# Row maxima in pairs on two 64-row halves of TensorE, beside the value products of an attention kernel

## The chip, the cores and the metric

The kernel runs on the 8 cores of one Trainium2 chip; each core computes one of the 8 images and they exchange nothing. The metric is the device time of the slowest core in microseconds. The kernel before takes 555.29 us (median of 3 runs, 554.67 to 555.89).

## The reference

Two attention layers follow each other on an image of 512 channels by 1024 pixels. Each layer does a group norm, a projection to q, k and v for 8 heads of 64 channels, softmax attention, an output projection and a residual. Cut to what matters, layer 0 is

```python
x_norm = _group_norm(x, norm_w, norm_b)
qkv = einsum('bchw,oc->bohw', x_norm, qkv_w) + qkv_b
attn = softmax(einsum('bhdi,bhdj->bhij', q * hd ** -0.5, k), axis=-1)
out = einsum('bhij,bhdj->bhdi', attn, v)
return x + einsum('bchw,oc->bohw', out, proj_w) + proj_b
```

and layer 1 is the same with other weights.

## The kernel before, in words

The 1024 keys stand in 8 tiles of 128, the 1024 queries in two halves of 512. A head is 8 steps, one for each key tile. In a step TensorE makes the scores of one key tile against both halves of the queries (two matmuls per half: L1081 over 128 rows, L1086 over 65 rows), into one of three score banks of PSUM; ScalarE takes the exponential out of the bank (L649). At every odd step TensorE makes the value products (L1096) of the two tiles before, in one group of four plain float32 products. Each of them shows as two matmuls in the trace, so that a group is a block of 8; half of them write PSUM rows 0 to 63 and half rows 64 to 127, and they run two at a time.

q and k are held as a high and a low part: `q_hh` has the high part twice (rows 0 to 63 and 64 to 127), `k_lh` has the low part of k in rows 0 to 63 and its high part in rows 64 to 127, `k_h1` has the high part in rows 0 to 63 and a row of ones.

The exponential needs a bound for each query, so while head h runs, TensorE also makes q times k for head h+1 with the queries on the partitions ("max" items, L994): per query tile one product of each half of the keys, 16 per head. Each fills one of three work banks W0, W1, W2 (bank3 to bank5), taken in turn, and VectorE reduces it to one column (`mx`, L714, "a maximum" below). After 8 of them VectorE joins the two halves (`mcol`, L722), and TensorE turns the columns into a row ("mrow", L1000), which ScalarE writes into row 64 of `q_lm`. The first scores of head h+1 wait for that row. Work banks are also taken by the q and k projections of the next pair of heads, by the sums of the probabilities ("den", L1012) and by the mrow items. Since three banks go round, an item that fills a bank waits for the one three items before it to be read.

Where these items stand is written by hand in `EVEN_STEPS` and `ODD_STEPS`: a string for each step, with four places separated by commas: ahead of the first half's scores, between the halves, behind the second half's scores, and at the end, behind the value products. M is a max item, Q and K projections, D a den, R an mrow. VectorE takes its work in the same order, with additions to `sum_dve` (L836), reciprocals (L843) and the normalizing of the head before (`o_nat`, L857) at fixed places: `ADD_AT`, `ADD_2_AT`, `RECIP_AT`, `NORMALIZE_AT` name a step and how many items of VectorE in that step come first. GpSimd adds the other probability tiles to `sum_pool` (L530) and splits weights (`w_lo`, L492). Heads 0 to 6 carry max items; the first head's own come from another table, `MIX`, in the start of each layer.

Of the kernel before, what the change touches and what calls it, by code (L numbers as in the profile page):

```python
# [24 lines left out]
HEADS, D = 8, 64  # L25
P = 128
# [39 lines left out]
def max_pair(head, tile):  # L66
    return [("max", head, tile * HALVES + n) for n in range(HALVES)]
# [55 lines left out]

EVEN_STEPS = ["MM,,,", "MM,,MM,", "D,MM,,", ",,MM,", ",MM,,", ",MM,,MM", ",,,R", ",,R,"]
ODD_STEPS = [",,,QQ", ",D,KK,", ",,MM,", ",,MM,", "MM,,,MM", ",,MM,R", ",MM,,MM", ",,MM,R"]
LAST_STEPS = [",,,", ",,,", ",,,", ",,,", ",D,,", ",,,", ",,,", ",,,"]


def head_slots():
    heads = []
    for h in range(HEADS):
        nxt, pair = h + 1, (h + 1) // 2
        queues = {"Q": [("q", pair, n) for n in range(HALVES)], "K": [("k", pair, n) for n in range(HALVES)],
                  "M": [i for t in range(JT) for i in max_pair(nxt, t)], "R": [("mrow", nxt, n) for n in range(HALVES)]}
        heads.append([])
        for step in LAST_STEPS if h == LAST else ODD_STEPS if h % 2 else EVEN_STEPS:
            slots = []
            for slot in step.split(","):  # L140
                items = []
                for kind in slot:
                    if kind == "D":
                        items += [("den", h - 1, 0)] if h else []
                    else:
                        items.append(queues[kind].pop(0))
                slots.append(items)
            heads[-1].append(slots)
        assert h == LAST or not (queues["M"] or queues["R"])
    return heads  # L150


SLOTS_OF = head_slots()
HEAD_ITEMS = [i for head in SLOTS_OF for step in head for slot in step for i in slot]

# [96 lines left out]
def upto(what, layer, item):  # L252

    return sum(len(o) for o in ORDER[what][:layer]) + ORDER[what][layer].index(item) + 1


def adds_upto(who, layer, head, tile):

    per_layer = sum(len(t) for t in TILES[who])
    return layer * per_layer + sum(len(t) for t in TILES[who][:head]) + TILES[who][head].index(tile) + 1  # L260
# [8 lines left out]
def build(nc, x, weights, params, y):  # L269
    ctx = ExitStack()  # L270

    def sb(name, shape, dt=F32):
        return ctx.enter_context(nc.sbuf_tensor(name, shape, dt))

    def sem(name):
        return ctx.enter_context(nc.semaphore(name))

    with ctx:
# [9 lines left out]
        q_hh = [sb(f"q_hh{i}", [P, T], F32R) for i in range(3)]  # L288
        q_lm = [sb(f"q_lm{i}", [D + 1, T], F32R) for i in range(3)]
        k_lh = [sb(f"k_lh{i}", [P, T], F32R) for i in range(3)]  # L290
        k_h1 = [sb(f"k_h1{i}", [D + 1, T], F32R) for i in range(3)]
# [38 lines left out]
        filled_act, filled_dve = sem("filled_for_act"), sem("filled_for_dve")  # L330
# [43 lines left out]
        def half_of(n):  # L374
            return slice(n * NH, (n + 1) * NH)

        def rows_of(half):
            return slice(half * D, (half + 1) * D)
# [540 lines left out]
        def _(pe):  # L919
            mm = nc.tensor.matmul  # L920
# [16 lines left out]
            def split(layer, chunk, n=HALVES - 1):  # L937

                pe.wait_ge(w_split, HALVES * (layer * CHUNKS + chunk) + n + 1)

            def claim_for(layer, item, place):
                kind = item[0]
                if kind in "qk":
                    claim(place, dve_drained, upto("dve", layer, ("lo", item, 1)))
                elif for_dve(item):
                    claim(place, dve_drained, upto("dve", layer, item))
                else:
                    claim(place, act_drained, upto("act", layer, item))

            def project(layer, item, place, kts):  # L950

                kind, a, n = item
                out = bank[place][:, :]
                for k in kts:
                    if kind == "v":
                        wh, wl = w_tiles(layer, WV0 if k < 2 else WV1)
                        tok = slice(a * P, (a + 1) * P)
                        done = three(out, (wh[:, k % 2, :], wl[:, k % 2, :]), (h_hi[:, k, tok], h_lo[:, k, tok]),
                                     k == 0, k == KT - 1, flip=True)
                    else:  # L960
                        wh, wl = w_tiles(layer, QK_CHUNK[a])
                        cols = slice(0, P) if kind == "q" else slice(P, 2 * P)
                        done = three(out, (wh[:, k, cols], wl[:, k, cols]), (h_hi[:, k, half_of(n)], h_lo[:, k, half_of(n)]),
                                     k == 0, k == KT - 1)
                    if k == KT - 1:
                        done.then_inc(filled_act, 1)

            def fill(layer, item, place):
                kind, a, n = item
                claim_for(layer, item, place)  # L970
                out = bank[place]
                if kind in ("q", "k", "v"):
                    if (kind, n) == ("q", 0):
                        split(layer, QK_CHUNK[a])
                    for k in range(KT):
                        if (kind, a) == ("v", 0):
                            split(layer, WV0 if k < 2 else WV1, k % 2)
                        project(layer, item, place, [k])
                elif kind == "max":

                    s = STACK[a]
                    t, half = divmod(n, HALVES)
                    part = a % 2

                    if n == 0:
                        for kk in (("q", a // 2, 0), ("k", a // 2, 0)):
                            pe.wait_ge(hi_copied, upto("copy", layer, ("copy", kk, part)))
                        pe.wait_ge(dve_drained, upto("dve", layer, ("lo", ("k", a // 2, 0), part)))
                    elif n == 1:
                        pe.wait_ge(hi_copied, upto("copy", layer, ("copy", ("k", a // 2, 1), part)))  # L990
                        pe.wait_ge(dve_drained, upto("dve", layer, ("lo", ("k", a // 2, 1), part)))
                    elif n == JT:
                        pe.wait_ge(hi_copied, upto("copy", layer, ("copy", ("q", a // 2, 1), part)))
                    mm(out[:, :], q_hh[s][:, t * P:(t + 1) * P], k_lh[s][:, half_of(half)],  # L994
                       start=True, stop=True).then_inc(filled_dve, 1)
                elif kind == "mrow":

                    pe.wait_ge(maxima_made, HALVES * (layer * HEADS + a) + n + 1)
                    for t in range(JT // HALVES):
                        done = mm(out[0:1, t * P:(t + 1) * P], mcol[:, n * 4 + t:n * 4 + t + 1], ident_r[:, :], start=True, stop=True)  # L1000
                    done.then_inc(filled_act, 1)
                elif a >= SPREAD:

                    pe.wait_ge(adds_pool, adds_upto("pool", layer, a, JT - 1))
                    for half in range(HALVES):
                        done = mm(out[rows_of(half), :], ones[:, :], sum_pool[:, half_of(half)], start=True, stop=True)
                    done.then_inc(filled_dve, 1)
                else:

                    pe.wait_ge(adds_pool, adds_upto("pool", layer, a, JT - 1))  # L1010
                    for c in range(QUARTERS):
                        done = mm(out[c * QP:(c + 1) * QP, 0:QN], ones[:, 0:QP], sum_pool[:, c * QN:(c + 1) * QN], start=True, stop=True)  # L1012
                    done.then_inc(filled_act, 1)
# [44 lines left out]
            def start(layer):  # L1058
                if layer == 0:
                    for kt in range(2):  # L1060
                        group_mean(layer, kt)
                        group_var(layer, kt)
                for kt in range(KT):
                    for n in range(HALVES):
                        for i, item in enumerate(part_items(layer, n)):
                            averages(layer, GROUPS_AT[layer].get((kt, n, i), []))
                            summed_item(layer, kt, item, i == 0 and n == 0)
                for item, place in mixed(layer):
                    fill(layer, item, place)
# [147 lines left out]
```

## Time and profile before

| | |
|---|---|
| median of 3 runs | 555.29 us |
| profiled execution | 554.37 us |
| its span, slowest core (core 7) | 552.6 us |
| spans of the 8 cores | 550.7 to 552.6 us |
| granted TensorE clock, all cores | 0.996 to 1.000 of 2.4 GHz |
| VectorE busy | 397.7 us |
| ScalarE busy | 298.7 us |
| GpSimd busy | 260.8 us |

Busy time says how much of the span an engine had something in work. A matmul's end is modelled, and neighbours overlap; what a matmul costs is read from the distance between two starts.

### The profile page before, as it was taken

The numbers are of one execution on the slowest core, as the hardware profiler recorded it, in microseconds if no ns is written. First come the engines' busy times: TensorE is split into PE (matmuls) and PEld (weight loads), VectorE is DVE, ScalarE is ACT, GpSimd is POOL, SyncE is SP. The second block draws the span as 40 slices with busy tenths as digits, with TensorE's granted clock in tenths as the row PEclk, the third lists the DMA queues.
The fourth block names the chain that finished last, engine by engine and source line by source line (L and its number), as shares of the span: only waits on it lengthen the run. The fifth ranks groups of instructions, "written<-read, shape, count | busy, mean of one in ns | idle before, by whom it ended". The sixth has DMA issues, their size and how long they took to land.

```text
span 552.6 us, 6549 instructions; the slowest of 8 cores (550.7 to 552.6 us)
## 1 busy us (share of the span) xinstructions
PE 526.1 (95%) x2320; PEld 331.1 (60%) x2320; DVE 397.7 (72%) x567; ACT 298.7 (54%) x517; POOL 260.8 (47%) x148
## 2 busy tenths in 40 slices
PE   1889999999999999999999899999999999999997
PEld 1568757555655565554778675755575556555466
DVE  5756764877688768859784667388768876885773
ACT  2343567655854594474144845764586558546410
POOL 5640092759087809382053007456817790848000
PEclk9999999999999999999999999999999999999999
DMA  7120010100010100021010001010001000000004
GB/s 229 39 78 0 0 40 1 58 1 19 0 59 1 57 7 13 1 95 39 2 38 1 0 1 38 1 59 1 20 1 57 1 20 1 20 1 20 0 0 153
DMA packets 8960, 16.18 MB, mean 29 GB/s; under 512 B 2144, under 2 KB 5216, under 8 KB 8928
## 3 DMA queue, kind: packets, MB, share of 16 engines
q1 hardware_dynamic: 8640, 15.47, 9.1%
q8 instruction: 19, 0.31, 0.2%
q10 hardware_dynamic: 288, 0.29, 0.2%
q14 instruction: 13, 0.11, 0.1%
HBM read 10.51 MB, written 2.10 MB: 23 GB/s over the span
## 4 chain that ended last, share of the span: by engine, by line
PE 84%; DVE 9%; issue 3%; ACT 2%; POOL 1%; DMA 1%; POOLq 0%; ACTq 0%
PE bank L934 29%; PE bank L1096 20%; PE bank L1081 11%; PE bank L994 10%; PE bank L1086 10%; DVE mx L714 3%; DVE o_nat L857 1%; PE bank L1000 1%; PE bank L1012 1%; DVE gain L758 1%; DMA x_res<-x 1%; DVE shift L761 1%; DVE mcol L722 1%; POOL h_lo L504 1%; ACT h_hi L567 1%
## 5 line engine op out<-in xcount | busy, mean ns | idle before, releaser
L714 DVE TENSOR_REDUCE mx<-bank 128x1 f32<-128x512 f32 x256 | 164.3, 684 | 52.1 <-PE bank L994 47.9
L649 ACT ACTIVATE probs<-bank 128x512 f32<-128x512 f32 x256 | 143.5, 598 | 93.2 <-PE bank L1086 87.4
L530 POOL TENSOR_TENSOR sum_pool<-sum_pool,probs 128x1024 f32<-128x1024 f32 x68 | 161.8, 2379 | 7.3 <-ACT probs L649 2.5
L1096 PE MATMUL bank<-probs,v_sb 128*64 128x512 f32 x512 | 124.4, 605 | 0.0
L530 POOL TENSOR_TENSOR sum_pool<-sum_dve,probs 128x1024 f32<-128x1024 f32 x14 | 33.2, 2370 | 188.7 <-ACT probs L649 173.6
L1081 PE MATMUL bank<-q_hh,k_lh 128*128 128x512 f32 x256 | 107.3, 419 | 0.0
L1086 PE MATMUL bank<-q_lm,k_h 65*128 65x512 f32 x256 | 101.8, 398 | 0.0
L994 PE MATMUL bank<-k_lh,q_hh 128*128 128x512 f32 x256 | 84.2, 409 | 4.2 <-DVE mx L714 1.7
L1081 PEld LDWEIGHTS bank<-q_hh,k_lh 128*128 128x128 f32 x256 | 48.4, 189 | 40.5 <-issue 18.7
L934 PE MATMUL bank<-h_hi,w_hi 128*128 128x512 f32 x160 | 65.6, 410 | 1.8 <-DVE h_lo L776 1.8
L1096 PEld LDWEIGHTS bank<-probs,v_sb 128*64 128x64 f32 x512 | 30.9, 136 | 57.7 <-issue 30.3
L994 PEld LDWEIGHTS bank<-k_lh,q_hh 128*128 128x128 f32 x256 | 46.9, 190 | 29.8 <-DVE mx L714 16.6
L934 PE MATMUL bank<-h_hi,w_lo 128*128 128x512 f32 x160 | 64.3, 402 | 0.0
L934 PE MATMUL bank<-h_lo,w_hi 128*128 128x512 f32 x160 | 64.1, 401 | 0.0
L492 POOL TENSOR_TENSOR w_lo<-w_stage,w_hi 128x512 fp32r<-128x512 f32 x32 | 43.1, 1364 | 33.6 <-ACT w_hi L554 33.6
L1086 PEld LDWEIGHTS bank<-q_lm,k_h 65*128 65x128 f32 x256 | 48.6, 190 | 8.9 <-issue 0.6
L706 DVE SCALAR_TENSOR_TENSOR q_lm<-bank,par,q_hh 64x512 fp32r<-64x512 f32 x32 | 23.8, 748 | 31.4 <-ACT q_hh L579 30.9
L934 PEld LDWEIGHTS bank<-h_hi,w_hi 128*128 128x128 f32 x160 | 31.3, 195 | 8.7 <-DVE h_lo L776 2.2
L607 ACT ACTIVATE q_lm<-bank 1x512 fp32r<-1x512 f32 x32 | 18.7, 585 | 31.2 <-PE bank L1000 30.9
L934 PEld LDWEIGHTS bank<-h_lo,w_hi 128*128 128x128 f32 x160 | 31.1, 194 | 7.0
L934 PEld LDWEIGHTS bank<-h_hi,w_lo 128*128 128x128 f32 x160 | 31.3, 195 | 6.2
L836 DVE TENSOR_TENSOR sum_dve<-probs 128x1024 f32<-128x1024 f32 x16 | 19.9, 1242 | 19.3 <-ACT probs L649 19.3
(72 smaller groups left out, 587.1 us busy)
## 6 DMA issues: line engine op xcount, KB each, us to landing
w_stage<-weights SPq DMA_DIRECT2D x16, 512.0 KB, 3.4
recips<-dens SPq DMA_DIRECT2D x96, 32.0 KB, 1.9
y<-x_res SPq DMA_DIRECT2D x8, 256.0 KB, 2.7
x_res<-x SPq DMA_DIRECT2D x3, 512.0 KB, 9.7
x_res<-x ACTq DMA_DIRECT2D x1, 256.0 KB, 5.8
x_res<-x SPq DMA_DIRECT2D x1, 256.0 KB, 5.6
par<-params ACTq DMA_DIRECT2D x1, 28.0 KB, 7.2
```

The costliest lines, as they stand in the source:

```text
L492: gp.tensor_tensor(w_lo[:, slot, half_of(n)], w_stage[chunk % STAGES][:, half_of(n)], w_hi[:, slot, half_of(n)].bitcast(F32), ALU.subtract ...
L530: gp.tensor_tensor(sum_pool[:, :], (sum_dve if first else sum_pool)[:, :], probs_of(layer, h, tile)[:, :], ALU.add).then_inc(adds_pool, 1)
L607: sc.activation(q_lm[STACK[a]][D:D + 1, half_of(n)], ps[0:1, :], ACT.Copy, scale=-1.0).then_inc(act_drained, 1)
L649: sc.activation(probs_of(layer, h, j)[:, half_of(n)], bank[SCORE_BANKS[g % 3]][:, :], ACT.Exp, scale=SCALE).then_inc(exps_done, 1)
L706: v.scalar_tensor_tensor(out=out, in0=ps[rows, :], scalar=bias, in1=hi.bitcast(F32), op0=ALU.add, op1=ALU.subtract).then_inc(dve_drained, 1)
L714: v.reduce_max(mx[:, t, n:n + 1], ps[:, :], axis=AX.X).then_inc(dve_drained, 1)
L836: v.tensor_tensor(sum_dve[:, :], so_far[:, :], probs_of(layer, h, tile)[:, :], ALU.add).then_inc(adds_dve, 1)
L934: done = mm(out, a, b, start=(first and i == 0), stop=(last and i == 2))
L994: mm(out[:, :], q_hh[s][:, t * P:(t + 1) * P], k_lh[s][:, half_of(half)], start=True, stop=True).then_inc(filled_dve, 1)
L1081: mm(out, k_lh[s][:, keys], q_hh[s][:, half], start=True, stop=False)
L1086: mm(out, k_h1[s][:, keys], q_lm[s][:, half], start=False, stop=True).then_inc(scores_made, 1)
L1096: done = mm(o_ps[h % 2][rows_of(half), :], v_sb[:, j, h * D:(h + 1) * D], probs_of(layer, h, j)[:, half_of(half)], start=(j == 0), stop=(j ...
```

## The change

Eleven of the sixteen pairs of max items per two heads (six while an even head runs, five while an odd one runs) are marked P. A P pair is made from the high part of k alone: the first half of the keys on rows 0 to 63 (`k_h1`), the second half on rows 64 to 127 (`k_lh`), each against the high part of q in the same rows. P pairs stand in the places just ahead of and just behind a group of value products. The number of max items, their banks in turn and the number of VectorE's maxima stay. The low part of k is left out of the bound of these rows.

```diff
-EVEN_STEPS = ["MM,,,", "MM,,MM,", "D,MM,,", ",,MM,", ",MM,,", ",MM,,MM", ",,,R", ",,R,"]
-ODD_STEPS = [",,,QQ", ",D,KK,", ",,MM,", ",,MM,", "MM,,,MM", ",,MM,R", ",MM,,MM", ",,MM,R"]
+EVEN_STEPS = ["MM,,,", ",,PP,PP", "D,,,", ",,PP,PP", ",MM,,", ",,PP,PP", ",,,R", ",,R,"]
+ODD_STEPS = [",,,QQ", ",D,KK,", ",,MM,", ",,PP,PP", ",MM,,", ",,PP,PP", "R,MM,,", ",,PP,R"]
+ROW_PAIRS = set()
...
+                    elif kind == "P":
+                        items.append(queues["M"].pop(0))
+                        ROW_PAIRS.add(items[-1])
...
-                    mm(out[:, :], q_hh[s][:, t * P:(t + 1) * P], k_lh[s][:, half_of(half)],
-                       start=True, stop=True).then_inc(filled_dve, 1)
+                    if item in ROW_PAIRS:
+                        rows = rows_of(half)
+                        keys = k_h1[s][0:D, :] if half == 0 else k_lh[s][D:P, :]
+                        mm(out[:, :], q_hh[s][rows, t * P:(t + 1) * P], keys[:, half_of(half)], start=True, stop=True).then_inc(filled_dve, 1)
+                    else:
+                        mm(out[:, :], q_hh[s][:, t * P:(t + 1) * P], k_lh[s][:, half_of(half)],
+                           start=True, stop=True).then_inc(filled_dve, 1)
```

TensorE in head 1 of layer 0, an odd head, around the value products of step 5, before (bank3 to bank5 are the work banks, bank7 collects the head's output, `mcol` into a bank is an mrow):

```order
L994 MATMUL bank4<-k_lh0,q_hh0 128x512
L994 MATMUL bank5<-k_lh0,q_hh0 128x512
L1096 MATMUL bank7<-probs1,v_sb 64x512 x2
L1096 MATMUL bank7<-probs2,v_sb 64x512 x2
L1000 MATMUL bank3<-ident_r,mcol 1x128 x4
L1081 MATMUL bank1<-q_hh2,k_lh2 128x512
L1086 MATMUL bank1<-q_lm2,k_h12 128x512
L994 MATMUL bank4<-k_lh0,q_hh0 128x512
L994 MATMUL bank5<-k_lh0,q_hh0 128x512
```

and now:

```order
L1003 MATMUL bank4<-k_h10,q_hh0 128x512
L1003 MATMUL bank5<-k_lh0,q_hh0 128x512
L1107 MATMUL bank7<-probs1,v_sb 64x512 x2
L1107 MATMUL bank7<-probs2,v_sb 64x512 x2
L1003 MATMUL bank3<-k_h10,q_hh0 128x512
L1003 MATMUL bank4<-k_lh0,q_hh0 128x512
L1011 MATMUL bank5<-ident_r,mcol 1x128 x4
L1092 MATMUL bank1<-q_hh2,k_lh2 128x512
L1097 MATMUL bank1<-q_lm2,k_h12 128x512
L1005 MATMUL bank3<-k_lh0,q_hh0 128x512
```

A pair now stands between the value products and the mrow; its second product takes bank4 again, which the pair ahead of the value products filled, and the mrow takes bank5.

TensorE in head 2 of layer 0, an even head, around the value products of step 1, now (bank0 to bank2 are score banks, `ones` is the den):

```order
L1003 MATMUL bank4<-k_h11,q_hh1 128x512
L1003 MATMUL bank5<-k_lh1,q_hh1 128x512
L1107 MATMUL bank7<-probs0,v_sb 64x512 x2
L1107 MATMUL bank6<-probs1,v_sb 64x512 x2
L1003 MATMUL bank3<-k_h11,q_hh1 128x512
L1003 MATMUL bank4<-k_lh1,q_hh1 128x512
L1023 MATMUL bank5<-sum_pool,ones 32x256 x4
L1092 MATMUL bank0<-q_hh1,k_lh1 128x512
```

and before:

```order
L994 MATMUL bank3<-k_lh1,q_hh1 128x512
L994 MATMUL bank4<-k_lh1,q_hh1 128x512
L1096 MATMUL bank7<-probs0,v_sb 64x512 x2
L1096 MATMUL bank6<-probs1,v_sb 64x512 x2
L1012 MATMUL bank5<-sum_pool,ones 32x256 x4
L1081 MATMUL bank0<-q_hh1,k_lh1 128x512
```

The third and fourth product of step 1 stood together ahead of the value products; now the second pair stands behind them, while VectorE's addition to `sum_dve` still comes between its third and fourth maximum of that step.

VectorE in head 6 of layer 0, around the second addition to `sum_dve`, before:

```order
L714 TENSOR_REDUCE mx<-bank4 128x1
L722 TENSOR_TENSOR mcol<-mx 128x4
L836 TENSOR_TENSOR sum_dve<-sum_dve,probs0 128x1024
L714 TENSOR_REDUCE mx<-bank5 128x1
L714 TENSOR_REDUCE mx<-bank3 128x1
L843 RECIPROCAL dens<-dens 128x128
```

and now:

```order
L842 TENSOR_TENSOR sum_dve<-sum_dve,probs0 128x1024
L720 TENSOR_REDUCE mx<-bank3 128x1
L720 TENSOR_REDUCE mx<-bank4 128x1
L728 TENSOR_TENSOR mcol<-mx 128x4
L720 TENSOR_REDUCE mx<-bank5 128x1
L720 TENSOR_REDUCE mx<-bank3 128x1
L849 RECIPROCAL dens<-dens 128x128
```

The addition, after which GpSimd may begin its own sum, comes ahead of the seventh and eighth maximum and of the first `mcol` instead of behind them.

## Rows read from the trace of the kernel before

**Rows 1.** The page, busy time, share and instructions of TensorE

```profile
PE 526.1 (95%) x2320; PEld 331.1 (60%) x2320; DVE 397.7 (72%) x567; ACT 298.7 (54%) x517; POOL 260.8 (47%) x148
```

**Rows 2.** The page, costliest groups: busy us, mean ns, idle before and releaser

```profile
L714 DVE TENSOR_REDUCE mx<-bank 128x1 f32<-128x512 f32 x256 | 164.3, 684 | 52.1 <-PE bank L994 47.9
...
L530 POOL TENSOR_TENSOR sum_pool<-sum_pool,probs 128x1024 f32<-128x1024 f32 x68 | 161.8, 2379 | 7.3 <-ACT probs L649 2.5
...
L994 PE MATMUL bank<-k_lh,q_hh 128*128 128x512 f32 x256 | 84.2, 409 | 4.2 <-DVE mx L714 1.7
```

**Rows 3.** Timeline of TensorE (start us, length us, count): around one value block

```profile
207.53 0.64 PE L994 MATMUL bank<-k_lh,q_hh 128*128 128x512 f32 x2
208.10 1.94 PE L1096 MATMUL bank<-probs,v_sb 128*64 128x512 f32 x8
209.97 0.73 PE L994 MATMUL bank<-k_lh,q_hh 128*128 128x512 f32 x2
210.53 0.40 PE L1081 MATMUL bank<-q_hh,k_lh 128*128 128x512 f32 x1
```

**Rows 4.** The same from inside that block: from its second, then its last pair

```profile
208.58 1.46 PE L1096 MATMUL bank<-probs,v_sb 128*64 128x512 f32 x6
...
209.44 0.60 PE L1096 MATMUL bank<-probs,v_sb 128*64 128x512 f32 x2
```

**Rows 5.** Timeline of TensorE's weight loads: four column tiles, two loads each

```profile
173.48 0.16 PEld L1012 LDWEIGHTS bank<-sum_pool,ones 128*32 128x32 f32 x8 [0.81 <-issue]
174.05 0.19 PEld L1081 LDWEIGHTS bank<-q_hh,k_lh 128*128 128x128 f32 x1 [0.41 <-issue]
```

**Rows 6.** Timeline of VectorE behind the value block of rows 3

```profile
210.50 2.69 DVE L714 TENSOR_REDUCE mx<-bank 128x1 f32<-128x512 f32 x4 [1.24 <-PE bank L994]
```

**Rows 7.** Timeline of TensorE in head 1 (odd), steps 5 to 7

```profile
106.20 1.94 PE L1096 MATMUL bank<-probs,v_sb 128*64 128x512 f32 x8
...
109.28 1.10 PE L994 MATMUL bank<-k_lh,q_hh 128*128 128x512 f32 x2 [0.28 <-DVE mx L714]
110.21 0.40 PE L1081 MATMUL bank<-q_hh,k_lh 128*128 128x512 f32 x1
...
112.64 1.94 PE L1096 MATMUL bank<-probs,v_sb 128*64 128x512 f32 x8
114.66 0.40 PE L1000 MATMUL bank<-ident_r,mcol 128*1 128x128 f32 x4
```

**Rows 8.** Timeline of VectorE in the same stretch

```profile
103.26 2.69 DVE L714 TENSOR_REDUCE mx<-bank 128x1 f32<-128x512 f32 x4 [1.24 <-PE bank L994]
105.99 1.19 DVE L722 TENSOR_TENSOR mcol<-mx 128x4 fp32r<-128x4 f32 x1
107.11 1.40 DVE L857 TENSOR_TENSOR o_nat<-bank,recips 64x512 f32<-64x512 f32 x2
108.53 5.27 DVE L714 TENSOR_REDUCE mx<-bank 128x1 f32<-128x512 f32 x8
113.84 0.68 DVE L722 TENSOR_TENSOR mcol<-mx 128x4 fp32r<-128x4 f32 x1
```

**Rows 9.** Timeline of GpSimd under the two mcol of rows 8

```profile
104.76 2.40 POOL L530 TENSOR_TENSOR sum_pool<-sum_pool,probs 128x1024 f32<-128x1024 f32 x1
...
112.14 2.36 POOL L530 TENSOR_TENSOR sum_pool<-sum_pool,probs 128x1024 f32<-128x1024 f32 x1
```

**Rows 10.** Timeline of ScalarE: the second exponential of step 6, head 1

```profile
110.88 0.60 ACT L649 ACTIVATE probs<-bank 128x512 f32<-128x512 f32 x1 [1.17 <-PE bank L1086]
```

**Rows 11.** Timeline of VectorE in head 2 (even)

```profile
118.82 1.22 DVE L836 TENSOR_TENSOR sum_dve<-probs 128x1024 f32<-128x1024 f32 x1
...
123.11 0.16 DVE L722 TENSOR_TENSOR mcol<-mx 128x4 fp32r<-128x4 f32 x1
...
127.27 0.94 DVE L843 RECIPROCAL dens<-dens 128x128 f32<-128x128 f32 x1
128.13 1.82 DVE L714 TENSOR_REDUCE mx<-bank 128x1 f32<-128x512 f32 x3
```

**Rows 12.** Timeline of GpSimd in head 6

```profile
231.74 2.37 POOL L530 TENSOR_TENSOR sum_pool<-sum_dve,probs 128x1024 f32<-128x1024 f32 x1 [7.54 <-DVE sum_dve L836]
```

**Rows 13.** Timeline of TensorE in head 4: the second mrow

```profile
187.23 0.40 PE L1000 MATMUL bank<-ident_r,mcol 128*1 128x128 f32 x4 [0.53 <-DVE mcol L722]
```

## The prediction

> **What bounds the kernel now.** I read the page's busy times first: TensorE has something in work for 95% of the span [rows 1]. The costliest groups come next: the max products of L994 were idle only 4.2 us in all before their starts, 1.7 us of it for VectorE's maxima [rows 2]. So TensorE's chain of starts sets the end, and less work there could pay. But VectorE is second: 256 maxima of 0.684 us [rows 2] and its other work crowd into the heads, and each maximum sets a work bank free. The timelines therefore matter more than the shares. They show three prices.
>
> The plain step: ten matmuls start between 110.21 and the block at 112.64, 2.43 us. The last takes the 0.33 of the way into a block (below), the other nine 0.233 each [rows 7].
>
> A change of tile shape: the last max product ahead of the block starts at 207.53 + 0.24 = 207.77, the block at 208.10: 0.33 instead of 0.23, so 0.10 lost on the way in. The block's first pair takes 0.48 (208.10 to 208.58), a later one 0.43 (two distances from 208.58 to 209.44): 0.05 for weights that nothing hides [rows 3, 4]. Out of the block: 209.44 to 209.97 is 0.53 instead of 0.43, 0.10 lost, and the two products behind take 0.56 instead of 0.47, again 0.10 [rows 3, 4]. So a change costs 0.10 for emptying the array and 0.05 (64 columns) or 0.10 (128 columns) for the first weights: about 0.35 a round trip.
>
> The `mcol` rule: VectorE's tiny `mcol` takes 0.16 us alone [rows 11], but 1.19 and 0.68 in head 1 [rows 8]. Both times it ends when GpSimd's addition does: 105.99 + 1.19 = 107.18 against 104.76 + 2.40 = 107.16, and 113.84 + 0.68 = 114.52 against 112.14 + 2.36 = 114.50 [rows 8, 9]. An `mcol` begun under an addition lasts until that addition ends, and up to 2.4 us can be lost so. The second mrow waits for it.
>
> **The change on TensorE.** 39 pairs per layer (24 in heads 0, 2, 4, 6; 15 in heads 1, 3, 5), 78 in all. Before, a pair costs 2 x 0.233 = 0.466. Now two products can run side by side, 0.233, but each pair stands between two shapes: it adds one change, 0.10 + 0.10 for 128-column weights. That is 0.43, a saving of 0.04 a pair and 78 x 0.04 = 3.1 us. No row shows row halves. From below, a change that cost nothing would leave 0.233, 18 us saved; from above, products that follow each other after two unhidden loads cost 0.466 + 0.10 + 0.20 = 0.77, 24 us lost. I take 0.43, since rows of column tiles are nearest: eight weight loads of four tiles stand within 0.16 us, so loads and products of different tiles do go together [rows 5].
>
> The Trainium skill (TensorEngine Tiling (Array Packing), Key Properties) says that changing the tiling mode, not only the tile, drains TensorE. It speaks against this change, and the 0.10 us on each side of the block agree. The same skill (TensorE: Matmul & The Clock Gate, Measured speedup vs the span model) prices packed tiles at one matmul and about 4 ns for each further one; an estimate by it gives a pair of 0.24 us before any change of mode, near the 0.233 taken above. No trace here shows row tiles.
>
> **The change on VectorE, odd heads.** I walk head 1 on the old clock. The value block of step 5 is at 106.07 instead of 106.20 (three pairs saved 0.04 each). Before it VectorE has the same maxima as before; then `mcol`, held to 107.18 by GpSimd, and `o_nat`; so the maxima of the pair ahead of the block begin at 108.53 and 109.14 as before [rows 8]. TensorE leaves the block at 106.07 + 1.87 = 107.94. Its next item used to be the mrow; it is now a pair, whose second product needs the bank whose maximum runs 108.53 to 109.22. It starts at 109.28 instead of 108.03: 1.25 us lost. The mrow needs the other bank, at 109.88: 0.17 lost behind the pair. Mrow and two score matmuls take about 0.76; the plain pair of step 6 begins at 110.64, and its second product waits for the maximum that ends at 111.10: 0.29 lost. A product behind a wait takes 0.1 more, as its weights come late too. Waits: 1.9 us. They replace the old ones in front of the two products at 109.28, due at 106.20 + 1.87 + 0.76 = 108.83 (0.45) and taking 0.93 instead of 0.47 (0.46) [rows 7]: 0.9. From 111.16, one product of 0.34, six matmuls of 0.233 and the change give a pair at 113.0 and the block at 113.42, against 112.64.
>
> Then the maxima of that pair: in rows 6 a maximum starts 0.53 after a product begun behind a change (209.97, 210.50) [rows 3, 6]; 113.53 + 1.29 = 114.82 issues `mcol`. GpSimd's addition of step 6 needs the exponentials of step 6; the second one began 0.67 after its scores at 110.21 [rows 7, 10]. Those scores now start at 111.50, so it runs 112.17 to 112.77; GpSimd starts at 112.9 and ends at 115.3. `mcol` ends there, and the mrow starts 0.15 later as now (114.66 against 114.52) [rows 7, 8], at 115.45 instead of 114.66. **+0.8 us an odd head, six of them: +4.8 us.**
>
> **Even heads.** Clock zero at the first pair behind the block of step 1. Maxima from 0.53 to 1.22, then the addition of 1.22 [rows 11], which still comes ahead of the fourth maximum: 1.2 to 2.45, that maximum to 3.15; its product now stands behind the block and not ahead of it. TensorE: pair 0.43, den 0.57 (173.48 to 174.05) [rows 5], eight score matmuls 1.97, change 0.10: the next pair at 3.07 needs that bank, 0.15 lost. The pair behind the second block comes at 5.5, its maxima at 6.03 and 6.64; behind them the first reciprocal, which stood in idle time before; 0.86 later (127.27 to 128.13) [rows 11] the maximum of the plain pair runs 8.1 to 8.8. The pair ahead of the third block, at 8.45, needs its bank: 0.35 lost, and 0.05 at the plain pair. Waits 0.55, saving 6 x 0.04 = 0.24: +0.3 in head 2, less 0.2 in layer 1, where the second mrow waited already (+0.1). Head 0 has no reciprocals and no den: 0. In head 4 the second mrow already waits, TensorE idle for 0.53, for a `mcol` [rows 13]; the added wait hides there, and GpSimd, which follows the earlier exponentials of step 2, runs a little earlier: -0.2.
>
> Head 6: the second `sum_dve` addition comes ahead of two maxima and `mcol`. GpSimd starts its sum right behind it (231.74) [rows 12]: at 4.5 on the clock, to 6.9. The first `mcol`, formerly ahead of it, is issued at 5.75 and held to 6.9. Maxima due at 6.03 slip by 0.85, and the plain pair with them: 0.85 + 0.15 + 0.3 - 0.25 = +1.05.
>
> **Sum.** Odd 4.8; head 2 +0.3 and +0.1; head 4 -0.4; head 6 +2.1; head 0 nothing: +6.9 us. The start of a layer, head 7 and the output projection are unchanged. 554.4 + 6.9 = 561.3 for an execution like the profiled one, whose time lies 0.9 under the median: **562.2 us**.
>
> **Rivals.** (1) The pairs' saving arrives. For it: TensorE is the bound, and idle time before max products is small. Against it: the banks above. If banks never decide, 555.3 - 3.1 = 552.2; if row halves also change shape for nothing, 555.3 - 18.2 = 537. The odd heads limit both, since their stall hangs on VectorE's clock, not on what a pair costs. Chance 0.16. (2) Slower by more, by one mechanism: the second `mcol` of each head misses the gap between two additions and is held through the next, 2.4 us [rows 2]. It decides when `mcol` is issued after the addition of step 6 has begun in even heads, or that of step 7 in odd ones. My walk has it 0.5 us clear in odd heads (114.8 against 115.4), and about as much in even ones. There the mrow comes 0.7 after `mcol`, so a miss costs 1.7. In heads 2, 4 and 6 of both layers: 562.2 + 6 x 1.7 = 572. Chance 0.12. (3) Pairs do not run side by side: each costs 0.2 to 0.33 more, 16 to 26 us, of which the waits cover perhaps a third: 562.2 + 13 = 575, taken at 0.25 us a pair. Against: rows 5. Chance 0.10. (4) The walk overstates the waits and they equal the saving: 555. Chance 0.10. Forecast: 0.52.
>
> **Numbers.** A run of this kernel can tell about 0.2% (1.1 us) from no change. Faster 0.16, same 0.11, slower 0.73. Range 554 to 571: it leaves out most of rival 1, which lies below, and the upper part of 2 and 3. The forecast alone: 559 to 566.
>
> **What would show it.** Two row-half products starting some 10 ns apart, and 0.43 us from a pair's start to the next shape (more: rival 3; under 0.3: the change of shape is cheap). In odd heads the second product of the pair behind the block of step 5 waits about 1.2 us for a maximum, and the mrow a little; the second `mcol` ends with GpSimd's addition, near 0.8 us later than now. In head 6 the first `mcol` takes over 1 us instead of 0.16. The prediction is wrong if L1003 shows no idle time released by maxima, or if odd heads are not longer.

## The result, and the profile after

The changed kernel takes 566.9 us (median of 4 runs, 565.34 to 567.62) against 555.53 us for the kernel before in the same comparison: a ratio of 1.0203, 95% interval 1.0178 to 1.0229. It is slower by about 2%, 11.4 us. The forecast was 562.2 us (+6.9 us), with a range of 554 to 571; 566.9 lies inside the range and just above the 559 to 566 given for the forecast alone. In some executions, of the kernel before too, the cores of one die or of both ran at a lower clock throughout and took some per cent longer; these are left out of all ratios and counts of cores below.

The first lines of the page of the changed kernel, for its slowest core (core 0), stand against [rows 1] and [rows 2]:

```profile
span 564.8 us, 6549 instructions; the slowest of 8 cores (558.5 to 564.8 us)
PE 534.6 (95%) x2320; PEld 316.7 (56%) x2320; DVE 392.2 (69%) x567; ACT 296.8 (53%) x517; POOL 259.5 (46%) x148
...
L720 DVE TENSOR_REDUCE mx<-bank 128x1 f32<-128x512 f32 x256 | 162.9, 681 | 64.9 <-PE bank L1003 44.6
...
L1003 PE MATMUL bank<-k_lh,q_hh 64*128 64x512 f32 x78 | 39.3, 504 | 3.9 <-DVE mx L720 3.9
L1003 PEld LDWEIGHTS bank<-k_h,q_hh 64*128 64x128 f32 x78 | 14.5, 185 | 45.3 <-DVE mx L720 26.9
```

TensorE is still busy for 95% of a span that has grown by 12 us, so the share alone says nothing of the loss. The weight loads of the first halves stood idle 45.3 us ahead of their starts, 26.9 us of it ended by VectorE's maxima. That points to VectorE but does not size the loss, as the products themselves show only 3.9 us idle; the loss is read from the distances between starts, below. The list of the cores shows something that the kernel before did not have, where all spans lay within 2 us:

```profile
core 0: 564.8 us, clock 0.985
...
core 4: 558.5 us, clock 1.000
...
core 6: 563.3 us, clock 0.990
```

Core 4 ran at full clock throughout and took 558.5 us, 6.1 us more than core 4 of the kernel before (552.4 us). Core 0 took another 6.3 us. The loss has two parts, one on every core and one that falls on some cores.

**The part on every core.** This is TensorE on core 4 in head 1, the stretch of [rows 7], from the pair ahead of the value block of step 5:

```profile
105.01 0.49 PE L1003 MATMUL bank<-k_h,q_hh 64*128 64x512 f32 x1
105.02 0.50 PE L1003 MATMUL bank<-k_lh,q_hh 64*128 64x512 f32 x1
105.45 1.94 PE L1107 MATMUL bank<-probs,v_sb 128*64 128x512 f32 x8
107.31 0.49 PE L1003 MATMUL bank<-k_h,q_hh 64*128 64x512 f32 x1
108.47 0.49 PE L1003 MATMUL bank<-k_lh,q_hh 64*128 64x512 f32 x1 [0.67 <-DVE mx L720]
109.07 0.40 PE L1011 MATMUL bank<-ident_r,mcol 128*1 128x128 f32 x4
109.30 0.45 PE L1092 MATMUL bank<-q_hh,k_lh 128*128 128x512 f32 x1
...
109.82 0.94 PE L1005 MATMUL bank<-k_lh,q_hh 128*128 128x512 f32 x2
```

The two halves of a pair start within 0.01 us of each other, and the next shape follows 0.43 to 0.44 us after the pair (105.01 to 105.45): exactly the price taken for a pair. The pair behind the block is torn apart: its first half starts at 107.31, its second at 108.47, 1.16 us later. GpSimd's addition, then VectorE at the same time, against [rows 8]:

```profile
103.98 2.37 POOL L536 TENSOR_TENSOR sum_pool<-sum_pool,probs 128x1024 f32<-128x1024 f32 x1
```

```profile
104.95 1.42 DVE L728 TENSOR_TENSOR mcol<-mx 128x4 fp32r<-128x4 f32 x1
106.30 1.40 DVE L863 TENSOR_TENSOR o_nat<-bank,recips 64x512 f32<-64x512 f32 x2
107.73 3.81 DVE L720 TENSOR_REDUCE mx<-bank 128x1 f32<-128x512 f32 x6
112.64 1.29 DVE L720 TENSOR_REDUCE mx<-bank 128x1 f32<-128x512 f32 x2 [1.10 <-PE bank L1003]
113.96 0.43 DVE L728 TENSOR_TENSOR mcol<-mx 128x4 fp32r<-128x4 f32 x1
```

The maximum that frees the bank runs 107.73 to 108.42, behind the two `o_nat` and an `mcol` that is held until GpSimd's addition ends (106.37 against 106.35), and the product starts at 108.47.

**The part on some cores.** This is TensorE on core 0 in head 3, at the same place:

```profile
163.12 0.50 PE L1003 MATMUL bank<-k_lh,q_hh 64*128 64x512 f32 x1 [0.65 <-DVE mx L720]
...
165.40 0.63 PE L1092 MATMUL bank<-q_hh,k_lh 128*128 128x512 f32 x1
165.83 0.63 PE L1097 MATMUL bank<-q_lm,k_h 65*128 65x512 f32 x1
166.26 0.63 PE L1092 MATMUL bank<-q_hh,k_lh 128*128 128x512 f32 x1
...
168.82 3.43 PE L1107 MATMUL bank<-probs,v_sb 128*64 128x512 f32 x8
```

and the windows of that stretch (busy us and count of TensorE, weight loads, VectorE, ScalarE, GpSimd; then the granted clock):

```profile
160.00:165.00 5.00, 4.22 (x20) 1.62 (x18) 4.87 (x8) 1.28 (x3) 4.84 (x3) 1.00 0.24 92
165.00:172.00 7.00, 7.00 (x17) 3.03 (x17) 4.35 (x5) 2.16 (x4) 5.57 (x3) 0.51 0.00 1
172.00:180.00 8.00, 8.00 (x43) 4.19 (x42) 4.75 (x8) 4.34 (x9) 1.29 (x2) 1.00 0.00 0
```

Score matmuls start 0.43 us apart instead of 0.233, and a value block lasts 3.43 us instead of 1.94. For about 7 us the granted clock is 0.51, the lower of the two levels, 1.2 GHz. It begins 1.9 us after the long wait ended. On core 0 this happens in heads 3 and 5 of the first layer, and each time head and all come out 3.0 us longer than the same head on core 4. Four more cores have it once each: 1 and 7 in head 1, 2 and 6 in head 3. In the kernel before no core has it in any head. Outside the heads it is nothing new: in every version some cores also run at the lower level for 3.4 to 6.8 us in the start of layer 0 (in the kernel before, cores 0 and 5), and core 0 has one such stretch here.

To see where time went, the length of a head is taken as the distance between the starts of the second mrow (L1000, now L1011) of that head and of the one before it, on a core at full clock. Against core 4 of the kernel before, in us:

| | head 0 | 1 | 2 | 3 | 4 | 5 | 6 | both layers |
|---|---|---|---|---|---|---|---|---|
| forecast, layer 0 (in layer 1 head 2 +0.1) | 0 | +0.8 | +0.3 | +0.8 | -0.2 | +0.8 | +1.05 | +6.9 |
| changed, layer 0 | -0.07 | +0.64 | +0.28 | +0.63 | +0.18 | +0.66 | +0.94 | |
| changed, layer 1 | +0.03 | +0.65 | +0.25 | +0.64 | +0.05 | +0.66 | +0.94 | +6.5 |

### The profile page after: what moved, and what is told of

Its sections match the earlier page's. It is cut to its first block, busy times and chain, and to the rows that moved or that the text cites. A ratio compares the mean times of both kernels' runs of the same rounds, so it can differ in the third digit from the quotient of the medians.

```text
span 564.8 us, 6549 instructions; the slowest of 8 cores (558.5 to 564.8 us)
## 1 busy us (share of the span) xinstructions
PE 534.6 (95%) x2320; PEld 316.7 (56%) x2320; DVE 392.2 (69%) x567; ACT 296.8 (53%) x517; POOL 259.5 (46%) x148
## 4 chain that ended last, share of the span: by engine, by line
PE 79%; DVE 13%; issue 3%; ACT 2%; DMA 1%; POOL 1%; SPq 0%; DVEq 0%; POOLq 0%
PE bank L940 28%; PE bank L1107 18%; PE bank L1092 11%; PE bank L1097 9%; DVE mx L720 6%; PE bank L1003 5%; PE bank L1005 4%; DMA w_stage<-weights 1%; DVE o_nat L863 1%; PE bank L1011 1%; DVE mcol L728 1%; PE bank L1023 1%; DVE gain L764 1%; POOL h_lo L510 1%; DVE sum_dve L842 1%
## 5 line engine op out<-in xcount | busy, mean ns | idle before, releaser
L655 ACT ACTIVATE probs<-bank 128x512 f32<-128x512 f32 x256 | 141.4, 599 | 91.5 <-PE bank L1097 82.4
L1107 PE MATMUL bank<-probs,v_sb 128*64 128x512 f32 x512 | 127.6, 619 | 0.0
L1092 PE MATMUL bank<-q_hh,k_lh 128*128 128x512 f32 x256 | 111.4, 435 | 0.0
L1097 PE MATMUL bank<-q_lm,k_h 65*128 65x512 f32 x256 | 103.0, 402 | 0.0
L498 POOL TENSOR_TENSOR w_lo<-w_stage,w_hi 128x512 fp32r<-128x512 f32 x32 | 41.9, 1326 | 38.0 <-ACT w_hi L560 38.0
L1003 PE MATMUL bank<-k_lh,q_hh 64*128 64x512 f32 x78 | 39.3, 504 | 3.9 <-DVE mx L720 3.9
L1003 PEld LDWEIGHTS bank<-k_h,q_hh 64*128 64x128 f32 x78 | 14.5, 185 | 45.3 <-DVE mx L720 26.9
L1005 PE MATMUL bank<-k_lh,q_hh 128*128 128x512 f32 x100 | 35.6, 424 | 4.2 <-DVE mx L720 1.9
L1003 PE MATMUL bank<-k_h,q_hh 64*128 64x512 f32 x78 | 39.4, 505 | 0.0
```

Of the source, the lines that this page charges most:

```text
L498: gp.tensor_tensor(w_lo[:, slot, half_of(n)], w_stage[chunk % STAGES][:, half_of(n)], w_hi[:, slot, half_of(n)].bitcast(F32), ALU.subtract ...
L655: sc.activation(probs_of(layer, h, j)[:, half_of(n)], bank[SCORE_BANKS[g % 3]][:, :], ACT.Exp, scale=SCALE).then_inc(exps_done, 1)
L1003: mm(out[:, :], q_hh[s][rows, t * P:(t + 1) * P], keys[:, half_of(half)], start=True, stop=True).then_inc(filled_dve, 1)
L1092: mm(out, k_lh[s][:, keys], q_hh[s][:, half], start=True, stop=False)
L1097: mm(out, k_h1[s][:, keys], q_lm[s][:, half], start=False, stop=True).then_inc(scores_made, 1)
L1107: done = mm(o_ps[h % 2][rows_of(half), :], v_sb[:, j, h * D:(h + 1) * D], probs_of(layer, h, j)[:, half_of(half)], start=(j == 0), stop=(j ...
```

## The experiments

The theory after the result: (A) the loss on every core comes from the order, by banks that stand behind VectorE's queue and by `mcol` held under GpSimd's additions; (A1) the clock falls where the long wait and row halves meet. The rivals: (B) row halves alone make the clock fall, (C) row halves are dear and the order is harmless. All time ratios below are against the kernel before, run beside each.

**The order alone.** In the step tables every `PP` became `MM`.

```diff
-EVEN_STEPS = ["MM,,,", ",,PP,PP", "D,,,", ",,PP,PP", ",MM,,", ",,PP,PP", ",,,R", ",,R,"]
+EVEN_STEPS = ["MM,,,", ",,MM,MM", "D,,,", ",,MM,MM", ",MM,,", ",,MM,MM", ",,,R", ",,R,"]
```

(and the same in `ODD_STEPS`)

> The changed order of max items, but every product on all 128 rows as before (no row halves). Theory A (the loss is the order: VectorE's queue holds banks back): each pair costs 0.466 us again instead of 0.43, so +0.04 x 78 = +3 us on a core at full clock against the changed kernel, less what the waits hide: full-clock cores at 560 to 562 us; odd heads +0.65 to +0.8 us each against the kernel before, head 6 +0.9 or more. On the clock, theory A says that the fall to 1.2 GHz follows the wait of 1.15 us in odd heads, so some cores still show it and the slowest core is at 565 to 570. Rival B (the row halves themselves are what the clock answers to): no fall in the heads, slowest core at 560 to 563. Rival C (row halves are dear, the order is harmless): 555 to 557.

Measured: 565.45 us, ratio 1.0181 (1.0163 to 1.0200). The two cores at full clock took 560.6 and 561.5 us. Odd heads are +0.66 to +0.71 us, even heads +0.1 to +0.2, +0.5 to +0.6, +0.4 to +0.5 and +1.2 to +1.3 (heads 0, 2, 4, 6). The order alone costs 8.9 us in the heads, more than the changed kernel's 6.5: row halves do save, and rival C is out. The long wait is there (core 0, head 1):

```profile
107.28 0.50 PE L1005 MATMUL bank<-k_lh,q_hh 128*128 128x512 f32 x1
108.37 0.49 PE L1005 MATMUL bank<-k_lh,q_hh 128*128 128x512 f32 x1 [0.59 <-DVE mx L720]
```

But the clock did not fall in any head of the profiled execution. Over four timed executions not one of 32 cores had a mean clock below 0.992; of the changed kernel's 32, 16 had. (A mean below 0.992 takes more than 9 us at the lower level, so more than one stretch of 6.8; it shows how often the clock falls, and can miss a core with a single fall.) So the wait alone is not enough, against what theory A said of the clock. On cores 3 and 4 head 0 of layer 0 came out 1.65 us longer than on the others: its second `mcol` was held for 2.37 us. That is the mechanism of rival 2 of the prediction, at the price of 1.7 us that it named.

**Row halves alone, in the old order.** P was put only where a pair already touched a value block (48 pairs).

```diff
-EVEN_STEPS = ["MM,,,", "MM,,MM,", "D,MM,,", ",,MM,", ",MM,,", ",MM,,MM", ",,,R", ",,R,"]
-ODD_STEPS = [",,,QQ", ",D,KK,", ",,MM,", ",,MM,", "MM,,,MM", ",,MM,R", ",MM,,MM", ",,MM,R"]
+EVEN_STEPS = ["MM,,,", "MM,,PP,", "D,MM,,", ",,PP,", ",MM,,", ",MM,,PP", ",,,R", ",,R,"]
+ODD_STEPS = [",,,QQ", ",D,KK,", ",,MM,", ",,PP,", "PP,,,MM", ",,PP,R", ",MM,,MM", ",,PP,R"]
```

> The order of the kernel before, with row halves only for the pairs that already stand next to a value block (three per even head, four per odd head, 48 in all). No wait is added. Theory A: each pair saves 0.04 us, 48 x 0.04 = 1.9 us: 553 to 554.5 us, and no clock fall in the heads beyond the kernel before. Rival B: the clock falls on some cores in some head and the slowest core is at 557 or more. Rival C: 555.5 or more, with pairs that cost over 0.47 us.

Measured: 555.64 us, ratio 0.9995 (0.9983 to 1.0006): no change, where 1 to 2.5 us had been expected. Head 0 gave back 0.11 to 0.16 us, where 3 x 0.04 was due, but odd heads only 0.00 to 0.06 instead of 0.16: there the second mrow waits for GpSimd's addition, whose time row halves do not move. All heads together came out 0.8 to 1.0 us shorter on every core, about half of the 1.9 us of 48 pairs. The time of the slowest core does not show it, as the start of layer 0 varied by more than 4 us between cores. No head had a fall and no core a clock below 0.992 (0 of 64), so rival B is out as well.

**The normalizing one step later in odd heads**, in the changed kernel.

```diff
-NORMALIZE_AT = (5, 4)
+NORMALIZE_AT = (5, 5)
```

> The changed kernel, with the normalizing of the head before moved one step later in odd heads, behind the maxima of step 5, so that no 1.4 us of o_nat stands ahead of the maxima which free the banks. Theory A: the 1.15 us wait of the pair behind the block of step 5 goes (under 0.2 us left), each odd head is back near its length before (0 to +0.2 instead of +0.65; the second mrow still waits for the GpSimd addition), full-clock cores 554.5 to 555.5. If the clock falls because of that wait, it no longer falls in odd heads and the slowest core is at 555 to 557. Rival B (row halves make the clock fall): cores still fall to 1.2 GHz in heads, 3 us each time, slowest core 559 to 562.

Measured: 558.34 us, ratio 1.0047 (1.0031 to 1.0062). TensorE and VectorE on core 2 in head 1:

```profile
105.08 1.94 PE L1107 MATMUL bank<-probs,v_sb 128*64 128x512 f32 x8
106.95 0.50 PE L1003 MATMUL bank<-k_h,q_hh 64*128 64x512 f32 x1
106.95 0.49 PE L1003 MATMUL bank<-k_lh,q_hh 64*128 64x512 f32 x1
107.38 0.40 PE L1011 MATMUL bank<-ident_r,mcol 128*1 128x128 f32 x4
```

```profile
104.58 1.42 DVE L728 TENSOR_TENSOR mcol<-mx 128x4 fp32r<-128x4 f32 x1
105.92 1.27 DVE L720 TENSOR_REDUCE mx<-bank 128x1 f32<-128x512 f32 x2
```

The maxima now follow `mcol` directly, and the pair starts whole: the 1.16 us are gone, and odd heads are at -0.04 to -0.01 us. Full-clock cores took 554.5 and 554.6 us as expected; the median is 1.3 us above the expected band. The slowest cores of the profiled execution (556.4 us) lost 1.5 us more than core 4 of the kernel before in the start of layer 0, where their clock was low for 3.4 us. The clock fell in no head (0 of 32 below 0.992), although all 78 pairs are row halves.

**VectorE's other work set into idle time**, beside the above.

```diff
-ADD_AT = ((1, 3), (1, 0))
-RECIP_AT = ({(4, 0): [0], (4, 1): [1]}, {(1, 1): [0, 1]})
-ADD_2_AT = (3, 0)
+ADD_AT = ((1, 2), (1, 0))
+RECIP_AT = ({(3, 2): [0], (4, 1): [1]}, {(1, 1): [0, 1]})
+ADD_2_AT = (3, 2)
```

> As the one before, and in even heads VectorE's work is set into its idle time: the first addition to sum_dve ahead of the third maximum of step 1, the first reciprocal behind the maxima of step 3, the second addition in head 6 behind its first mcol. Theory A: the waits of 0.15 and 0.35 us in even heads and the 0.85 us in head 6 go; even heads save 0.2 us each against the kernel before instead of losing 0 to 0.94; odd heads 0 to +0.2: full-clock cores 551 to 553, the median 552.5 to 555 us, faster than before by up to 0.5%. Rival B: clock falls in heads, 556 to 560.

Measured: 560.89 us, ratio 1.0098 (1.0079 to 1.0117), a miss: slower than without these moves. Odd heads stayed at 0.0, but heads 2, 4 and 6 became +0.3 to +0.4, +0.7 to +0.8 and +1.2 to +1.3 us. VectorE on core 1 in head 4, then in head 6:

```profile
178.06 1.63 DVE L728 TENSOR_TENSOR mcol<-mx 128x4 fp32r<-128x4 f32 x1
179.61 0.94 DVE L849 RECIPROCAL dens<-dens 128x128 f32<-128x128 f32 x1
180.47 1.81 DVE L720 TENSOR_REDUCE mx<-bank 128x1 f32<-128x512 f32 x3
...
232.80 0.16 DVE L728 TENSOR_TENSOR mcol<-mx 128x4 fp32r<-128x4 f32 x1
232.88 1.23 DVE L842 TENSOR_TENSOR sum_dve<-sum_dve,probs 128x1024 f32<-128x1024 f32 x1
234.02 0.95 DVE L849 RECIPROCAL dens<-dens 128x128 f32<-128x128 f32 x1
234.88 1.22 DVE L720 TENSOR_REDUCE mx<-bank 128x1 f32<-128x512 f32 x2
```

In head 4 the time taken for idle is the time in which `mcol` is held, 1.63 us here; the reciprocal behind it then stands in front of the next maxima, and the banks come free later still. In head 6 the move did free the first `mcol` (0.16 us instead of 1.23), but the addition and the reciprocal now stand together between it and the maxima, about 2 us, and TensorE's plain pair waits for those. The three moves were made in one run, so their shares are not known apart.

**Where row halves and the long wait meet.** Two halves of the changed kernel: full products in odd heads alone, and full products in even heads alone.

```diff
-ODD_STEPS = [",,,QQ", ",D,KK,", ",,MM,", ",,PP,PP", ",MM,,", ",,PP,PP", "R,MM,,", ",,PP,R"]
+ODD_STEPS = [",,,QQ", ",D,KK,", ",,MM,", ",,MM,MM", ",MM,,", ",,MM,MM", "R,MM,,", ",,MM,R"]
```

> The changed kernel, with full 128-row products in the pairs of odd heads (where the wait of 1.15 us stands) and row halves in even heads alone. Theory A1 (the clock falls only where the long wait and row halves stand within a few us of each other): no fall in odd heads, odd heads still +0.65 us each by the wait, full-clock cores 558.5 to 559, the slowest core no more than 2 us above them, median 561 to 563 instead of 567. Rival A2 (row halves anywhere suffice): falls in even heads too, median 565 or more.

> The changed kernel, with full products in even heads and row halves in odd heads alone. Even heads as in the run with the order alone (+0.2, +0.6, +0.4, +1.25 us for heads 0, 2, 4, 6 of a layer), odd heads +0.65: full-clock cores 560 to 561. Theory A1: falls of 3 us each in odd heads on some cores, as in the changed kernel, so a slowest core of 565 to 568 and a median of 567 to 570. Rival A2 with even heads as the place: no more falls than before, 563 to 565.

Measured with full products in odd heads: 562.72 us, ratio 1.0121 (1.0103 to 1.0139); odd heads +0.65 to +0.70 us, even heads as in the changed kernel, no fall in any head of the profiled execution and 0 of 24 cores below a clock of 0.992. With full products in even heads: 570.91 us, ratio 1.0265 (1.0247 to 1.0284), slower than the changed kernel itself; 9 of 24 cores below 0.992, and the profiled execution has three falls, all in odd heads. The slowest core there, two of them (heads 1 and 5 of layer 1), in the list of cores and in one window:

```profile
core 4: 561.5 us, clock 0.997
core 5: 569.1 us, clock 0.985
```

```profile
380.00:389.00 9.00, 8.59 (x25) 3.84 (x25) 6.33 (x9) 2.98 (x5) 7.59 (x4) 0.63 0.01 2
```

A profiled execution passes 48 odd heads (six on each of eight cores). With the long wait and row halves in them there were 9 falls in 96 (six in the changed kernel, three in this one), and each began 1.9 to 2.3 us after the long wait ended. With the long wait and full products there was none in 96 (the order alone, and full products in odd heads; the wait is about 0.05 us shorter there). With row halves and no long wait there was none in 192 (the two runs with the later normalizing above, and two of the runs below). The one fall in an even head is in the retimed kernel, on core 3 in head 4 of layer 1, where a pair of row halves stands 1 us ahead of a plain product that starts 1.64 us after the one before it. That is another long wait with row halves near it; such waits in heads 4 and 6 (1.3 to 1.6 us) gave this one fall in 32 passages. In these runs, then, the clock fell only where both stood close together, as theory A1 says, but even there in one odd head of ten.

**`mcol` as a reduction.** The same value by VectorE's reduction over the pair of halves, put into the kernel before and into the changed one.

```diff
-                    v.tensor_tensor(mcol[:, tiles], mx[:, tiles, 0], mx[:, tiles, 1], ALU.max).then_inc(maxima_made, 1)
+                    v.reduce_max(mcol[:, tiles], mx[:, tiles, :], axis=AX.X).then_inc(maxima_made, 1)
```

> The kernel before, with mcol made by a reduction over the two halves (TENSOR_REDUCE) instead of an element-wise maximum (TENSOR_TENSOR). Theory A (the two-operand form of VectorE is what GpSimd's addition holds up): mcol takes 0.1 to 0.2 us everywhere, also under an addition; the two waits of 0.45 us in each odd head go and the second mrow no longer waits: 1.0 us per odd head and 0.7 us in head 4, together 2 x (3 x 1.0 + 0.7) = 7.4 us: 547 to 550 us. Rival (any short operation of VectorE between SBUF tiles is held, or the hold is a wait for something else that ends then): mcol stays at up to 1.4 us and the time at 555 to 556.

> The changed kernel with the same reduction for mcol. Theory A: the first mcol of an odd head ends 1.2 us earlier, so the maxima of the pair ahead of the block of step 5 come 1.2 us earlier and the wait of 1.15 us shrinks to under 0.2; the first mcol of head 6 is no longer held either (-0.85 us). Odd heads 0.3 to 0.9 us shorter than in the kernel before, even heads as in the changed kernel but head 6: full-clock cores 549 to 552. With the long wait gone the clock does not fall in heads, median 551 to 555. Rival as above: 566 to 567, no change.

Measured in the kernel before: 548.38 us, ratio 0.9868 (0.9852 to 0.9883). Odd heads are 0.95 to 0.97 us shorter, head 4 by 0.73 to 0.84. VectorE, then GpSimd, on core 2 in head 1:

```profile
103.94 0.16 DVE L722 TENSOR_REDUCE mcol<-mx 128x4 fp32r<-128x8 f32 x1
104.01 1.40 DVE L857 TENSOR_TENSOR o_nat<-bank,recips 64x512 f32<-64x512 f32 x2
105.44 1.29 DVE L714 TENSOR_REDUCE mx<-bank 128x1 f32<-128x512 f32 x2
```

```profile
102.73 2.38 POOL L530 TENSOR_TENSOR sum_pool<-sum_pool,probs 128x1024 f32<-128x1024 f32 x1
```

`mcol` runs for 0.16 us in the middle of an addition of GpSimd that lasts from 102.73 to 105.11. All 32 of them take 0.160 to 0.163 us. Here the form with two operands from SBUF is held; `o_nat`, also a TENSOR_TENSOR but with one operand from PSUM, runs under the addition at its 0.7 us. In the kernel before, on all cores, 192 of the 256 `mcol` took 0.5 us or more, and every one of them ended within 0.04 us of the end of an operation of GpSimd; the other 64 took 0.16 to 0.17 us. Two operands are not the only form that is held: a TENSOR_SCALAR, which reads one tile, in the start of layer 0 (L769, `probs` from `x_res`) took 1.40 to 1.50 us when it began under GpSimd's split of weights and 0.53 to 0.55 otherwise. The Trainium skill (SBUF — State Buffer, SBUF: two separate sides) describes the port pair that VectorE and GpSimd share as an exclusive lock, held for the whole instruction, which a VectorE operation with two SBUF inputs also needs. The trace agrees: the `mcol` of [rows 8] was held for 1.19 us, this one, with a single input, was not.

Measured in the changed kernel: 552.7 us, ratio 0.9942 (0.9924 to 0.9960), 14 us less than the changed kernel. The full-clock core took 548.0 us, 1 us less than expected. Odd heads are at -0.58 to -0.54 us, head 6 at +0.23 to +0.28 instead of +0.94, and the clock fell in no head (0 of 32 below 0.992). Still, the kernel before with the same reduction takes 548.38 us: the changed order costs 4.3 us also where no `mcol` is held.

**The best of both, and one more.** Row halves in the old order with the reduction; and the changed order with the reduction and the later normalizing.

> The order of before, row halves for the 48 pairs that touch a value block, and mcol as a reduction. In the run with those pairs alone odd heads gave back 0.02 to 0.05 us instead of 4 x 0.04, since the second mrow waited there for GpSimd's addition. With that hold gone, theory A says each pair's 0.04 us reaches the end: 0.12 us per even head and 0.16 per odd head, 1.9 us in all, against the kernel with the reduction alone: full-clock cores 542.5 to 543.5, median 546 to 547, faster than before by 1.5 to 1.7%. Rival (a pair in its place beside the block is worth nothing): 548 to 549, as the reduction alone.

> The changed kernel with mcol as a reduction and, in odd heads, the normalizing one step later: both causes of the long wait out. Theory A: no wait over 0.3 us in odd heads, which come to 1.0 to 1.2 us shorter than in the kernel before (0.57 with the reduction alone); even heads as with the reduction alone (-0.1, +0.3, -0.4, +0.3). Full-clock cores 544.5 to 546, median 548 to 550: no better than the kernel before with the reduction, since the waits of even heads use up the pairs' saving. No fall of the clock in heads. Rival (the waits of odd heads come from the bank order itself and not from what stands ahead of the maxima): 552 to 553 as with the reduction alone.

Measured: row halves in the old order with the reduction take 546.95 us, ratio 0.9834 (0.9819 to 0.9848), the fastest version here. Odd heads are 1.09 to 1.14 us shorter than before (0.12 to 0.18 beyond the reduction alone, where 4 x 0.04 was due), head 0 by 0.09 to 0.12 (3 x 0.04), and heads 2, 4 and 6 by 0.05 to 0.09 beyond the reduction alone, less than the 0.12 expected. The full-clock core took 542.4 us against 543.1 and 544.9. So in odd heads and in head 0, where nothing else waits, the pair's price reaches the end.

The other is a miss: 554.07 us, ratio 0.9962 (0.9947 to 0.9976), odd heads at -0.36 us and not -1.0 to -1.2. VectorE on core 2 in head 1:

```profile
109.57 1.40 DVE L863 TENSOR_TENSOR o_nat<-bank,recips 64x512 f32<-64x512 f32 x2
111.00 2.48 DVE L720 TENSOR_REDUCE mx<-bank 128x1 f32<-128x512 f32 x4
```

With `mcol` at 0.16 us, VectorE is idle behind it, and `o_nat` would fit there; moved behind the maxima of step 5 it stands in front of those of step 6. The move helped only while `mcol` was held.

## Why the prediction was right, and where it was not

- **The price of a pair: right.** 0.43 us to the next shape, halves less than 0.01 us apart; with the reduction, pairs in the old order give back about 0.04 us each in odd heads and in head 0.
- **The odd heads: right in place and mechanism, a little long.** The second half waited 1.16 us (1.25 forecast), the mrow 0.17, the plain pair 0.21 (0.29), and the second `mcol` ended with GpSimd's addition. Forecast +0.8 us a head, measured +0.63 to +0.66.
- **Heads 0, 2 and 6: right in the main.** Head 0 nothing; head 2 +0.28 in layer 0, where +0.3 was forecast, and +0.25 in layer 1 (0.17 to 0.28 over the cores), where +0.1 was; head 6 +0.94 against +1.05, by the first `mcol`, held for 1.23 us where 1.15 was forecast. The reduction, which frees that `mcol`, takes 0.7 us of it away; the causes in head 2 were not tested apart.
- **Head 4: wrong in sign, small.** Forecast -0.2, measured +0.18 and +0.05. The step "the added wait hides there" missed what happens to its first `mcol`. Before, GpSimd's split of weights held it for 1.01 us. Now it is issued at 178.93, inside the addition that runs from 178.19 to 180.55, and is held for 1.63 us (core 4), which puts the maxima of step 4 back.
- **From a core at full clock to the slowest core: wrong.** The sum of 6.9 us was nearly right for a core at full clock: 6.5 in the heads, and 558.5 us for core 4, where 552.4 + 6.9 = 559.3 was due. In part this is luck, as the odd heads were put 0.9 us too long in all and the even heads 0.5 us too short. The start of a layer, head 7 and the output projection were unchanged there, as forecast. The step that failed is the one that added the 6.9 us to an execution's slowest core, with no term for the clock: two stretches at 1.2 GHz in the heads cost core 0 another 6.0 us, about half of the 12.2 us by which the slowest core's span grew. No rival had them. That 566.9 us still lies in the range is luck, since its upper part was there for rivals 2 and 3, which did not happen.
- **Rival 3 (pairs in series)** is out by the starts; **rival 1**, that the saving arrives, holds only in the old order, where about half of it reached the end of the heads, and most of it once `mcol` was no longer held. **Rival 2** (the second `mcol` misses its gap) did not happen in the changed kernel, but in head 0 on two of eight cores with the order alone and on three with full products in even heads. **Rival 4** (waits equal to the saving) is out: the waits cost the heads 6.5 us net.

## What to carry to other kernels

Where one engine is 95% busy, follow the resource that the second engine frees: a cheaper product is worth nothing if its bank stands behind that engine's queue, and moving work to save 0.04 us a pair cost 0.65 us in each odd head. Look for operations whose length varies with what another engine does; a 0.16 us operation that was held for up to 2.4 us gave 7.4 us when it took another form. After a change to TensorE's shapes and waits, read the granted clock of every core, stretch by stretch, since the slowest core decides.

## What was not expected of the hardware

A wait of 1.1 us on TensorE did not lower its clock with full products around it, nor did 78 pairs of row halves without that wait; both together did, on five of the eight profiled cores, for about 7 us and 3.0 us of time each. Why only some cores and some heads, and what exactly tips it, no run here settles. A plain maximum of 128 x 4 values was held for up to 2.37 us by a GpSimd addition (head 0 of the kernel before), while the reduction to the same values ran under it at 0.16 us.
